# Earlier gates for the later chunks and a third filler matmul in the idle steps of a fused mixture-of-experts and recurrent kernel

**Profile.** How to read it: one execution, slowest core, us unless ns; L and a number is a source line. 1 busy time by engine, 2 the same in 40 slices (tenths; PEclk the granted TensorE clock), 3 DMA queues, 4 the chain that set the end, 5 groups by cost and what they waited for, 6 DMA issues and landing times.

```text
span 235.2 us, 7793 instructions; the slowest of 8 cores (226.7 to 235.2 us)
## 1 busy us (share of the span) xinstructions
PE 226.8 (96%) x3193; PEld 218.0 (93%) x3193; DVE 93.1 (40%) x469; ACT 85.1 (36%) x615; POOL 1.5 (1%) x11
## 2 busy tenths in 40 slices
PE   7889989699999999999999999999999999999996
PEld 6879988699999999999999999999999999888885
DVE  1626434132354336344534454444444443221221
ACT  2204224133344434444444344344433443222221
POOL 2000000000000000000000000000000000000000
PEclk9995899657999999999999999999999999755555
DMA  4995003200012002300120012001300000000000
GB/s 130 303 305 175 0 3 89 98 0 3 0 34 84 4 0 33 84 3 0 35 85 3 3 31 84 4 3 31 84 3 3 24 3 3 1 25 0 4 14 11
DMA packets 5550, 10.59 MB, mean 45 GB/s; under 512 B 1104, under 2 KB 2570, under 8 KB 5514
## 3 DMA queue, kind: packets, MB, share of 16 engines
q1 hardware_dynamic: 5366, 9.99, 14.8%
q10 hardware_dynamic: 148, 0.10, 0.1%
HBM read 9.01 MB, written 1.08 MB: 43 GB/s over the span
## 4 chain that ended last, share of the span: by engine, by line
PE 90%; DMA 5%; DVE 2%; issue 1%; SPq 0%; ACT 0%; DVEq 0%
PE up L379 38%; PE rec L379 27%; PE acc L379 23%; DMA gate_bc<-scratch 2%; PE spare L379 2%; DMA w_raw<-w_in 2%; DMA scratch<-comb_t 1%; DVE u L791 0%; DVE hs L801 0%; DVE b_parts L783 0%; SPq L337 0%; SPq L335 0%; ACT state_parts L625 0%; DVE hit L715 0%; DVE top L713 0%
## 5 line engine op out<-in xcount | busy, mean ns | idle before, releaser
L379 PE MATMUL up<-x,w_raw 128*128 128x128 f32 x512 | 91.7, 303 | 0.6 <-DMA w_raw<-w_in 0.6
L631 ACT ACTIVATE spare<-rec 128x8 f32<-128x8 f32 x256 | 41.5, 162 | 122.6 <-PE rec L379 122.6
L841 DVE TENSOR_TENSOR state_parts<-spare,state_parts 128x8 f16<-128x8 f32 x255 | 42.5, 167 | 107.5 <-ACT spare L631 101.8
L379 PEld LDWEIGHTS up<-x,w_raw 128*128 128x128 f32 x512 | 70.5, 199 | 1.1 <-DMA w_raw<-w_in 0.8
L379 PE MATMUL acc<-hs,w_raw 128*128 128x128 f32 x384 | 69.4, 306 | 1.0 <-DVE hs L801 0.8
L379 PE MATMUL rec<-state_parts,wh_hi 128*128 128x8 f16 (+1 forms) x1052 | 62.9, 166 | 2.5 <-DVE state_parts L841 2.5
L379 PE MATMUL rec<-state_parts,wh_lo 128*128 128x4 f16 x1020 | 64.8, 168 | 0.3 <-ACT state_parts L625 0.3
L379 PEld LDWEIGHTS rec<-state_parts,wh_lo 128*128 128x128 f16 x1020 | 54.1, 101 | 6.5 <-ACT state_parts L625 2.4
L379 PEld LDWEIGHTS acc<-hs,w_raw 128*128 128x128 f32 x384 | 53.5, 202 | 1.3 <-DVE hs L801 1.0
L379 PEld LDWEIGHTS rec<-state_parts,wh_hi 128*128 128x128 f16 x1052 | 45.0, 97 | 2.7 <-DVE state_parts L841 2.6
L625 ACT ACTIVATE state_parts<-rec 128x8 f16<-128x8 f32 x255 | 43.9, 172 | 4.7 <-PE rec L379 4.7
(11 more groups left out here) (65 smaller groups left out, 49.9 us busy)
## 6 DMA issues: line engine op xcount, KB each, us to landing
w_raw<-w_in SPq DMA_DIRECT2D x14, 256.0 KB, 10.2
gate_bc<-scratch SPq DMA_DIRECT2D x7, 512.0 KB, 4.7
x<-x_in SPq DMA_DIRECT2D x1, 896.0 KB, 9.6
out<-x SPq DMA_DIRECT2D x7, 128.0 KB, 1.8
w_raw<-w_in SPq DMA_DIRECT2D x2, 128.0 KB, 3.5
small<-s_in SPq DMA_DIRECT2D x1, 256.0 KB, 12.1
x<-x_in SPq DMA_DIRECT2D x1, 128.0 KB, 2.5
out<-x SPq DMA_DIRECT2D x2, 64.0 KB, 2.0
```

The costliest lines, as they stand in the source:

```text
L379: return pe.matmul(dst, w, v, start=start, stop=stop, skip_group_check=True)
L631: act.activation(state(t), z(t), ACT.Tanh, scale=1.0 / Z_SCALE).then_inc(h_done, 1)
L841: dve.tensor_tensor(low_part(t), state(t), high_part(t), ALU.subtract).then_inc(h_lo_done, 1)
```

**Timings so far.**

| | value |
|---|---|
| time, median of 3 | 236.31 us |
| profiled execution, its own time | 236.96 us |
| its span, slowest core (core 5) | 235.2 us |
| spans of cores 0 to 7 | 228.9, 230.2, 229.4, 228.5, 233.5, 235.2, 226.7, 229.6 us |
| mean granted TensorE clock, cores 0 to 7 | 0.919, 0.916, 0.913, 0.915, 0.898, 0.888, 0.921, 0.915 |
| core 5 busy: TensorE matmul, VectorE, ScalarE | 226.8 us (96%), 93.1 us (40%), 85.1 us (36%) |
| core 5, longest wait of TensorE | 2.5 us for VectorE, before 43.12 us |
| core 5, filler matmuls | 81, mean 466 ns |
| core 5, x of chunks 1 to 7, one load | 896 KB, 9.6 us from issue to landing |

**Task.**

```python
# layer 0
shared_out = einsum(silu(x_flat @ sw1.T) * (x_flat @ sw3.T), sw2)          # hidden 512
s = sigmoid(x_flat @ router_w.T + t_bias_flat)                             # 8 experts
_, topk_idx = top_k(s + router_bias, 2)
gates = s_sel / (sum(s_sel) + EPS)
H = gelu(einsum('nd,ehd->enh', x_flat, rw1)); O = einsum('enh,edh->end', H, rw2)   # hidden 128 each
x = x + (shared_out + einsum('end,ne->nd', O, combine)) / 3
# layer 1
xW = einsum('ntd,dh->nth', x, Wx) + b
next_h = tanh(prev_h @ Wh + xw)       # 256 steps, one after the other
x = x + h
```

**Modification.** x of the later chunks is loaded in two pieces (chunks 1 to 3 after the fifth weight piece, 4 to 7 after the sixth), ahead of the piece with D2 and D3. Their logits follow T6 in two parts, and the turn of chunk 0's gates follows D1. The turn of the later gates moves from step 1 to ahead of D10 of chunk 0, and its copy ahead of the residual. The start (bias and h0 product) follows D11 where it stood behind D8. The split of Wh comes last on ScalarE and VectorE. The idle steps get budget * 3 // 4 fillers: three where there were two. The orders of VectorE's work in chunk 0 follow suit.

```diff
--- before.py
+++ after.py
@@ -46,6 +46,8 @@
 LATER_TILES = ALL_TILES - 1
 
 
+X_AFTER, WX_AFTER, WH_AFTER = {5: slice(1, 4), 6: slice(4, 8)}, 12, 13
+LOGIT_PARTS = [range(0, 1)] + [range(tiles.start, tiles.stop) for tiles in X_AFTER.values()]
 LOGIT_OPS, ROUTE_OPS = 1, 21
 ROUTED = (ROUTE_OPS + 2, ROUTE_OPS + 1)
 
@@ -67,7 +69,6 @@
 for _piece in LOADS:
     _ends.append(_ends[-1] + len(_piece) * UNIT_COLS)
 PIECES = list(zip(_ends, _ends[1:])) + [(WX, W_COLS)]
-X_AFTER, WX_AFTER, WH_AFTER = 7, 12, 13
 
 
 def place(unit):
@@ -84,6 +85,7 @@
 INPUT_LAG = 2
 
 WARM_UPS = 10
+IDLE_MMS = 3
 HEAD, PASSES, BACKLOG, DVE_LAG = 4, 4, 4, 2
 EXTRA = {14: 2, 24: 2}
 
@@ -143,7 +145,7 @@
                 elif unit == f"D{BLOCKS - 1}":
                     last[c] = t
                     inputs += [(t + INPUT_LAG, c, i) for i in range(INPUT_MMS)]
-        idle[t] = budget // 2 if next_d[0] == CHUNKS else 0
+        idle[t] = budget * IDLE_MMS // PASSES if next_d[0] == CHUNKS else 0
         c, b = next_squash
         if made.get((c, 2 * b if b < SHARED else b + SHARED), TIME) < t:
             act.setdefault(t, []).append(("squash", c, b))
@@ -172,23 +174,22 @@
 
 
 PE_WORK, ACT_WORK, DVE_WORK, IDLE = plan()
-TURN_STEP = 1
 
 FIRST_PE = (
-    "T0 T1 time_bias logits0 T2 T3 T4 D0 T5 T6 D1 T7 D2 D3 logits1 T8 T9 turn_gates T10 spread0 spread1 T11 D4 T12 "
-    "D5 T13 D6 T14 D7 T15 D8 start D9 D10 D11 inputs"
+    "T0 T1 time_bias logits0 T2 T3 T4 D0 T5 T6 logits1 logits2 D1 turn_gates T7 D2 T8 spread0 D3 T9 spread1 T10 T11 "
+    "D4 T12 D5 T13 D6 T14 D7 T15 D8 D9 turn_later D10 D11 start inputs"
 ).split()
 FIRST_ACT = (
-    "squash0 scores0 bias squash1 squash2 squash3 scores1 squash4 squash5 wx squash6 squash7 squash8 wh squash9 "
-    "squash10 squash11"
+    "squash0 scores0 bias squash1 squash2 squash3 scores1 squash4 squash5 squash6 wx squash7 squash8 squash9 "
+    "squash10 squash11 wh"
 ).split()
 FIRST_DVE = (
-    "cond pick half0 product0 time_bias routeA0 routeA1 routeA2 routeA3 routeA4 half1 routeA5 routeA6 product1 "
-    "routeA7 routeA8 routeA9 routeA10 bias half2 routeA11 routeA12 routeA13 product2 routeA14 routeA15 routeA16 "
-    "routeA17 routeA18 half3 routeA19 routeA20 product3 routeA21 routeA22 routeB0 split_gates "
-    "routeB1 routeB2 routeB3 product4 routeB4 routeB5 routeB6 product5 routeB7 routeB8 routeB9 product6 routeB10 "
-    "routeB11 product7 routeB12 routeB13 product8 routeB14 routeB15 product9 routeB16 wh product10 routeB17 product11 "
-    "routeB18 routeB19 residual0 residual1 routeB20 routeB21"
+    "cond pick half0 product0 time_bias routeA0 routeA1 routeA2 routeA3 half1 routeA4 product1 routeA5 half2 routeA6 "
+    "routeA7 product2 routeA8 routeA9 routeA10 routeA11 half3 routeA12 routeA13 routeA14 routeA15 routeA16 "
+    "routeA17 routeA18 routeA19 routeA20 routeA21 routeA22 bias routeB0 split_gates product3 routeB1 "
+    "routeB2 routeB3 product4 routeB4 routeB5 product5 routeB6 routeB7 product6 routeB8 routeB9 routeB10 "
+    "product7 routeB11 routeB12 product8 routeB13 routeB14 product9 routeB15 routeB16 product10 routeB17 routeB18 "
+    "product11 routeB19 routeB20 routeB21 copy_gates residual0 residual1 wh"
 ).split()
 
 
@@ -257,7 +258,7 @@
         small_loaded = sem("small_loaded")
         wh_loaded = sem("wh_loaded")
         b_loaded = sem("b_loaded")
-        x_loaded = [sem(f"x_loaded{i}") for i in range(2)]
+        x_loaded = [sem(f"x_loaded{i}") for i in range(1 + len(X_AFTER))]
         w_loaded = [sem(f"w_loaded{i}") for i in range(len(PIECES))]
         comb_stored = sem("comb_stored")
         picks_made = sem("picks_made")
@@ -335,8 +336,11 @@
             sp.dma_start(x[:, 0], x_in[0:P * KT * TOK].rearrange("(p n) -> p n", p=P)).then_inc(x_loaded[0], 16)
             for n, (a, b) in enumerate(PIECES[:-1]):
                 sp.dma_start(w_raw[:, a:b], w_in[a * P:b * P].rearrange("(p n) -> p n", p=P)).then_inc(w_loaded[n], 16)
-                if n + 1 == X_AFTER:
-                    sp.dma_start(x[:, 1:], x_in[P * KT * TOK:].rearrange("(p n) -> p n", p=P)).then_inc(x_loaded[1], 16)
+                if n + 1 in X_AFTER:
+                    tiles = X_AFTER[n + 1]
+                    part = x_in[tiles.start * P * KT * TOK:tiles.stop * P * KT * TOK]
+                    sp.dma_start(x[:, tiles], part.rearrange("(p n) -> p n", p=P)
+                                 ).then_inc(x_loaded[1 + list(X_AFTER).index(n + 1)], 16)
                 if n + 1 == WX_AFTER:
                     sp.dma_start(w_raw[:, WX:], w_in[WX * P:].rearrange("(p n) -> p n", p=P)
                                  ).then_inc(w_loaded[len(PIECES) - 1], 16)
@@ -386,18 +390,18 @@
                              small[:, RT + k * EXPERTS:RT + (k + 1) * EXPERTS], k == 0, k == KT - 1)
                 ins.then_inc(t_bias_done, 1)
 
-            def logits(group):
-
-                tiles = (range(0, 1), range(1, ALL_TILES))[group]
-                if group == 0:
+            def logits(part):
+
+                tiles = LOGIT_PARTS[part]
+                if part == 0:
                     pe.wait_ge(small_loaded, 16)
-                else:
+                elif part == 1:
                     pe.wait_ge(routed[0], LOGIT_OPS)
-                pe.wait_ge(x_loaded[group], 16)
+                pe.wait_ge(x_loaded[part], 16)
                 for n in tiles:
                     for k in range(KT):
                         ins = mm(logit_bank[:, n * EXPERTS:(n + 1) * EXPERTS], x[:, n, k, :],
-                                 small[:, RW + k * EXPERTS:RW + (k + 1) * EXPERTS], n == tiles[0] and k == 0)
+                                 small[:, RW + k * EXPERTS:RW + (k + 1) * EXPERTS], part < 2 and n == tiles[0] and k == 0)
                 ins.then_inc(logits_done, 1)
 
             def turn_first_gates():
@@ -410,6 +414,7 @@
             def turn_later_gates():
 
                 pe.wait_ge(routed[1], ROUTED[1])
+                pe.wait_ge(hs_done, SHARED + EXPERTS // 2)
                 pe.transpose(later_gates[0:LATER_TILES * EXPERTS, 0:P],
                              per_token["comb"][:, 1:, :].rearrange("p t e -> p (t e)"),
                              small[:, EYE:EYE + P]).then_inc(comb_turned[1], 1)
@@ -439,8 +444,6 @@
                     pe.wait_ge(w_loaded[piece_of(col)], 16)
                     if i == 0:
                         pe.wait_ge(x_loaded[0], 16)
-                if k == 0 and c == 1 and i == 0:
-                    pe.wait_ge(x_loaded[1], 16)
                 ins = mm(up_bank(c, i), w_raw[:, col:col + P], x[:, c, k, :], k == 0, k == KT - 1)
                 if k == KT - 1:
                     ins.then_inc(up_done, 1)
@@ -547,6 +550,8 @@
                     logits(n)
                 if what == "turn_gates":
                     turn_first_gates()
+                if what == "turn_later":
+                    turn_later_gates()
                 if what == "spread":
                     spread_gates(n)
                 if what == "T":
@@ -571,8 +576,6 @@
                 weights_low(t)
                 weights_high(t)
                 moe(t)
-                if t == TURN_STEP:
-                    turn_later_gates()
                 for _ in range(IDLE[t]):
                     mm(up[0][:, 0:2 * P], ones[:, 0:P], ones[:, :], True)
 
@@ -699,7 +702,7 @@
                     per_token[n][:, tiles, :] for n in ("logit", "score", "sel", "hit", "first", "mask", "comb"))
                 if op == 0:
                     dve.wait_ge(t_bias_copied, 1)
-                    dve.wait_ge(logits_done, group + 1)
+                    dve.wait_ge(logits_done, (1, len(LOGIT_PARTS))[group])
                 elif op == LOGIT_OPS:
                     dve.wait_ge(score_done, group + 1)
                 else:
@@ -855,6 +858,8 @@
                     routing(0, n)
                 if what == "routeB":
                     routing(1, n)
+                if what == "copy_gates":
+                    copy_gates()
                 if what == "split_gates":
                     split_gates()
                 if what == "half":
@@ -868,8 +873,6 @@
                 if t + 1 < TIME - 1:
                     state_low(t + 1)
                 moe(t)
-                if t == TURN_STEP + 1:
-                    copy_gates()
                 if t >= GROUP and t % GROUP == ADD_SLOT:
                     add_states(t // GROUP - 1)
             add_states(TIME // GROUP - 1)
@@ -892,8 +895,9 @@
 
     x_np = np.asarray(x).reshape(CORES, SEQS, CHUNKS, STEPS, KT, P).transpose(0, 2, 5, 4, 3, 1)
     x_first = np.ascontiguousarray(x_np[:, 0]).reshape(CORES, -1)
-    x_later = np.ascontiguousarray(x_np[:, 1:].transpose(0, 2, 1, 3, 4, 5)).reshape(CORES, -1)
-    x_np = np.concatenate([x_first, x_later], axis=1)
+    x_later = [np.ascontiguousarray(x_np[:, tiles].transpose(0, 2, 1, 3, 4, 5)).reshape(CORES, -1)
+               for tiles in X_AFTER.values()]
+    x_np = np.concatenate([x_first] + x_later, axis=1)
```

**Estimate beforehand.** The prediction took the slowest core to be bound by late gates with their half-clock stretch and by the tail's fallen clock. 236.3 us less 6 early and 4.3 in the tail gave about 226 us, range 222 to 238.

**After the run.** Change in run time: -4.3%.

The changed kernel takes 226.84 us (median of 4 runs, 224.93 to 227.26) against 236.73 us of the kernel before in the same comparison; the ratio is 0.957, with a 95% interval of 0.950 to 0.965. In some executions of any kernel here the cores of one die have a lower granted clock and the time is some per cent longer; the medians count every execution, the ratios leave those out. Every span and every mean clock moved: the spans are 219.9 to 225.0 us where they were 226.7 to 235.2, the mean granted clocks 0.970 to 0.992 where they were 0.888 to 0.921.

A forecast was written before the change was run, and what follows sets the result against it.

The forecast's parts named there:

- third filler: Idle steps of the tail: it adds 0.17 us, almost wholly in idle time, making a step 0.51 + 0.22 = 0.73 us.
- the stall on the gates: Later chunks: TensorE idles 2.5 us for late gates, then runs at half clock; leaving about 7 us earlier should end both.
- strongest rival: Tail: three fillers fail to hold the clock, steps take 1.17 us, kernel about 241.5 us; chance about one in four.
- the term of -0.5 us: First chunk: its own reordering lets later logits fill part of the idle time; 3 us of spread between cores stays.
- -6 us early: Dense part of the slowest core: ends about 6 us earlier, with gates turned early and the first chunk reordered.
- -4.3 us in the tail: Idle steps at the end: if the clock holds, some 36 steps save 0.12 us each, 4.3 us.

**Why the prediction was right.**

**The main cause.** The kernel became 9.9 us faster (236.73 to 226.84 us) because TensorE no longer stalls for the later chunks' gates and no longer loses its full clock twice behind the start of the recurrence. Both are read in the part of a core's span behind the first tanh of the recurrence. That part took 195.7 to 203.2 us before and takes 190.0 us after on every core; two causes share the difference, the late gates and the missing third filler in the idle steps at the end (the tail), and each was put back alone. With two fillers instead of three and all else changed, the kernel took 232.74 us instead of 226.84, and the part behind the first tanh 194.2 to 195.1 us. With the later gates turned late again and all else changed, it took 230.82 us, with 192.1 to 194.7 us behind the first tanh on cores 4 to 7. The gates alone turned early in the kernel before gave 194.5 to 194.9 us there, and three fillers alone 191.3 to 194.6 us. The two x pieces and the early logits add nothing here: with them, three fillers and the late gates the part took what three fillers alone gave. These add up: 190.0 us, plus 4.2 to 5.1 us for the tail at half clock, plus 1 to 8.5 us for the stall on the gates and the half-clock stretch behind it, is the 195.7 to 203.2 us of the kernel before, within 0.5 us.

**The stall on the gates.** The prediction said that TensorE waits 2.5 us for the later chunks' gates and then runs at half clock, that this is most of the 8.5 us by which the slowest core trailed the fastest, and that turning the gates about 7 us earlier ends both. The mechanism held, and so did "most": core 5, the slowest, took 6.9 us more than core 6, the fastest, behind the first tanh (203.2 against 196.3 us), and 1.6 us more ahead of it. The prediction did not say by which path TensorE came to wait: VectorE sat idle for 3.0 us until the gates had landed for the product that reads them, and a part of the recurrent state, which stands behind that product in VectorE's program, kept TensorE waiting 2.5 us. On core 5 the loads were issued at 37.3 us, 5.3 us after the first tanh; now they are issued at 31.5 us, 1.2 us ahead of it, so 6.5 us earlier by that clock, land by 37.0 us and are first read at 40.4 us. From 43 to 50 us core 5 starts 117 matmul records at clock 1.00 where it started 67 at 0.50. The idle time is the smaller part: on core 5 the stall was 2.5 us, and the rest of its 203.2 us over the 194.7 us or so that the kernel has without it, some 6 us, is the clock.

The loss of the clock goes with the stall: in the three kernels whose gates leave late (before, three fillers alone, late gates put back) 13 of the 24 profiled cores show a half-clock stretch that starts at 39 to 46 us, next to the stall, and in the three whose gates leave early none of 24 does. How long the stall is does not settle it: in the kernel with the late gates put back a wait of 1.2 us (core 4) was followed by the fall and one of 1.8 us (core 6) was not. What decides is open.

**The third filler.** The prediction said that a third filler would fit into the idle time of a step at full clock (0.51 + 0.22 = 0.73 us) and hold the clock, and named as its strongest rival that it would not hold it, with 1.17 us a step and 241.5 us in all (its own terms give 236.3 - 6 + 11.5 = 241.8 us). The clock held at 1.00 up to the last matmul on all cores. The size of a step was slightly over: 0.46 + 0.25 = 0.71 us, the same as the 0.70 to 0.72 us with two fillers at full clock, so the third filler costs nothing. The gain behind it, forecast as 4.3 us, was 4.2 to 5.1 us by core.

How this is read from a profile: not from the busy time of the matmuls, which is full in every case, but from the weight loads (PEld). The first line is a window of the kernel before, core 5, with two fillers a step at full clock (length; PE, PEld, DVE, ACT, POOL busy with records; granted clock; DMA share; GB/s). The second is the wait of the weight loads in that window (us in total, times, longest). The last is a window of the changed kernel, core 7, with three fillers a step:

```profile
200.00:202.80 2.80, 2.80 (x42) 2.00 (x42) 0.63 (x5) 0.98 (x8) 0.00 (x0) 1.00 0.00 0
PEld rec L379 <- ACT state_parts L625: 0.8, 4, 0.2
...
200.00:210.00 10.00, 10.00 (x160) 8.85 (x157) 2.53 (x15) 3.45 (x28) 0.00 (x0) 1.00 0.05 16
```

With two fillers the weight loads wait 0.2 us for the state in each 0.72 us step, with three under 0.1 us in a step of 0.71 us. With two, the granted clock falls from 1.00 to 0.50 some 3 to 6 us after such steps begin and never comes back. In the steady part of the kernel before, from 70 to 195 us on core 5, where the weight loads are busy 124 of 125 us, it stays 1.00 throughout. The Trainium skill, "TensorE: Matmul & The Clock Gate", section "What's actually happening", has the granted clock follow how busy TensorE has been recently, which agrees with these rows. The same page, section "HAM oscillation — how this bites in real kernels", gives as the rule to avoid long idle gaps between matmuls; here the clock fell with waits of 0.2 us in each step and no long gap, so in this loop keeping to that rule was not enough.

**The first chunk.** The prediction counted its reordering as -0.5 us and left 3 us of spread between the cores in place. The spread of the first tanh was 3.5 us before and 5.1 us after. In the profiled executions with the old order (the kernel before, with three fillers, and with gates turned early) the first tanh starts at 30.4 to 35.8 us, 32.8 us on average of 24 cores; with the new order (changed kernel, and with two fillers) at 30.0 to 36.2 us, 32.4 us on average of 16. So -0.4 us, but well inside the scatter. The scatter can be taken out, because the start goes with how long the clock stood at half: the cores with some 3 us of half clock start at 30.7 us on average in either order (six cores old, seven new), and those with some 14 us at 35.6 us old and 35.3 us new (four and two cores). So the term of -0.5 us is not borne out, and nothing measurable stands in its place. The waits changed their names rather than their sum (3.1 us of idle time of TensorE a core ahead of the first tanh, on average, before and after). The waits of TensorE in the changed kernel, core 7:

```profile
PE rec L418 <- DVE comb L752: 0.5, 1, 0.5
PE spare L383 <- DMA x<-x_in: 0.4, 1, 0.4
```

A wait of 0.8 us for a product and one of 0.5 us for the residual are gone; in their place stand 0.4 to 1.8 us for the x pieces, depending on the core, and 0.5 us for the last routing operation ahead of the turn. What spreads the cores is the half clock in this chunk, and the waits do not foretell it: core 7 waits least of the eight for x and loses most. Windows of the changed kernel on its earliest core, 3, and then on its latest, 7 (columns as in the windows above):

```profile
18.00:23.00 5.00, 5.00 (x39) 4.51 (x39) 2.47 (x13) 1.80 (x6) 0.00 (x0) 0.97 0.60 183
23.00:28.00 5.00, 4.51 (x42) 4.32 (x40) 3.04 (x16) 1.35 (x4) 0.00 (x0) 1.00 0.00 0
...
18.00:23.00 5.00, 5.00 (x22) 4.43 (x21) 1.47 (x7) 0.44 (x2) 0.00 (x0) 0.50 0.60 202
23.00:28.00 5.00, 5.00 (x25) 4.88 (x26) 2.07 (x11) 1.46 (x5) 0.00 (x0) 0.53 0.00 2
```

Both do the same work; core 7 stays at half clock 10 us longer and starts its recurrence 5.1 us later (35.01 against 29.95 us). The slowest core after the change is the one that lost most here. That is why its gain is 10.2 us of span (235.2 to 225.0) although the part behind the first tanh went from 203.2 to 190.0 us, 13.2 us: its first chunk ended 3.0 us later than that of the slowest core before.

**The sum.** Forecast were -6 us early and -4.3 us in the tail, 226 us; measured 226.84 us. On the slowest core: -13.2 us behind the first tanh, of which some 4.7 us are the tail and 8.5 us the gates, and +3.0 us ahead of it, so -5.5 us where -6 was said. The first idle filler, which marks the end of the dense part, starts at 197.3 us on the slowest core before and at 192.1 us on the slowest after, 5.2 us earlier. That the sum came out within 1 us is in part luck: the gates gave 8.5 us on that core where some 5.5 us were counted for them, and 3.0 us went back in a first chunk for which -0.5 us was counted, because the core that is slowest now lost most clock there.

**Left open.** Why the first chunk's half-clock stretch lasts from nothing to over 10 us on cores with the same work was not tried. With the turn of the later gates taken out of the first chunk, the recurrence started at 27.95 to 30.61 us on six of eight cores. One of them kept clock 1.00 throughout the first chunk. The other five, with some 3 us of half clock, start at 29.8 us on average, where the changed kernel's order gives 30.7 us. So the new order probably gains about 0.9 us, and the turn ahead of D10 gives it back in waiting and work; that is an estimate, from few cores. Turned behind the input projection, the gates still arrived in time in the kernel before; the two were not tried together with the rest of the change.

**What to carry to other kernels.**

When the slowest core trails the others, cut each core's trace at a moment that all share, such as the first step of the recurrence: scatter that remains on one side of the cut belongs to that side, and a part that takes the same time on every core is free of what scatters. It need not be free of loss: with the gates early and two fillers the part behind the first tanh was 194.5 to 194.9 us on every core and still lost 4.7 us to the half clock of the idle steps. A stall of 1 to 2.5 us on TensorE is to be priced with the half-clock stretch that may follow it, here up to 6 us more, and a small operation whose result must travel through DRAM should be issued early enough that the result is there before its first use (here some 3 us earlier did it). An operation that waits for a load can also hold up what stands behind it in its engine's program, as the state part did here on VectorE. Filler matmuls in a latency-bound loop should fill the idle time of the step at full clock; here one too few let the clock fall, and the loop then took 0.85 us a step where its latency allows 0.71 us.

**What the runs showed of the hardware.**

- Two fillers and three take the same 0.71 us a step at full clock, but with two the granted clock falls to 0.50 within 3 to 6 us of the first such step, on every profiled core of the three kernels with two, and stays there for the 30 us or so that are left; with three it stayed 1.00 up to the last matmul, on every profiled core of the three kernels that had them.
- At half clock a two-filler step takes 0.63 + 0.22 = 0.85 us with no idle time in the matmul record, and still does not win the clock back in those 30 us. With four large matmul records a step (1.06 + 0.19 = 1.25 us at half clock) it came back, after 3 to 14 us by core.
- A stall costs very different amounts by core: in the kernel before, waits of 1.0 to 2.5 us cost 1 to 8.5 us, by whether and how long the clock stayed at half afterwards.
